# Newton steps over PSUM operands, one more unit of lag, and three routing steps moved in VectorE's order

## The chip, the cores and the metric

The kernel runs on one NeuronCore of a Trainium2 chip. Five engines work from their own in-order queues and meet through semaphores: TensorE (PE, matmuls; its weight loads are listed as PEld), VectorE (DVE), ScalarE (ACT), GpSimd (POOL) and SyncE (SP, which only issues DMAs here). The metric is the device time of one execution, the median of three runs. About 0.2% is what a measurement of this kernel can tell from no change.

## The reference, cut to what matters

The input is 8 sequences of 512 tokens with 128 channels. For every sequence the reference computes

```
qkv = x @ qkv_w.T + qkv_b                        # 16 heads of 8 channels
k, v = layernorm over the 8 channels of a head   # rsqrt(var + 1e-5)
kv   = einsum(k, v) / 512 * temperature + attn_bias
att  = einsum(q, kv) + x
x    = layernorm(x + gelu(att @ p1_w.T + p1_b) @ p2_w.T + p2_b + x)
scores = sigmoid(x @ gate_w.T) + gate_bias       # 64 experts in 8 groups
keep the 4 best groups, then the 6 best experts; comb = their scores over their sum
x = layernorm(x + shared expert + sum over experts of comb * (silu(x@eg.T) * (x@eu.T)) @ ed.T)
```

in float32. The expert part is by far the largest.

## The kernel before, in words

**Precision.** Every operand of a matmul is split into a rounded high part and a low part (`x_hi`, `x_lo` and so on); a product is three matmuls (function `three`, lines 330 to 332: high by high, low by high, high by low).

**Tiling.** A sequence is one tile of 128 channels by 512 tokens. The experts' hidden columns are cut into 33 *units* of 128 (unit 0 is the shared expert, the others hold two experts each). A *batch* is one sequence's pass over its 33 units, in steps 0 to 32. In each unit:

- PE computes gate and up (`gate_up`, six matmuls of 512 columns) into two alternating pairs of PSUM banks (units 0 and 18 use the spare banks A[0] and A[1]);
- ACT computes silu of the gate (`gate_act`, L586);
- DVE multiplies it by up from PSUM (`product`, L885, result in `work`);
- POOL multiplies by the routing weight (`scale`, L804, not for unit 0);
- ACT casts the result to the high part (`hidden_hi`, L596), DVE subtracts for the low part (`hidden_lo`, L900);
- PE multiplies both by the down weights into `y_ps` (`down`, three matmuls).

**Order.** The order is written by hand. `batch` on each engine goes through the steps; at step j ACT runs `gate_act(j)` and then `hidden_hi(j - 1)`, DVE runs `product(j)` and then `hidden_lo(j - LO_LAG)` with LO_LAG 2, and PE runs `gate_up(j)` and then `down(j - LAG)` with LAG 4. The last units of a batch are finished in the first steps of the next one. The attention part and the routing of the *next* sequence are threaded into the same batch: the tables `PE_AT`, `ACT_AT`, `DVE_AT`, `POOL_AT`, `KV_ROOTS` and `LN_ROOTS` give a place (step, side) to each piece; AHEAD is before the step's gate work, AMID between it and the hidden work, BEHIND after that.

**The pieces the change touches.**

- `rsqrt` (from L928) computes 1/sqrt(var) on DVE in 11 small instructions, each waiting for the one before: L937 (variance), L941 (first guess by integer arithmetic), then three rounds of L945, L947, L949. `kv_rstds` runs it 128 columns wide for the head norms (steps 5 to 8), `ln_rstds` 4 or 8 columns wide for the layer norms (steps 22 to 24). Its tensors `var`, `tmp` and `rs` are in SBUF. `normalise_kv` (L973) multiplies k and v by the result.
- `rest_x` (L906) makes the low part of the next sequence's x; `kv_proj` (PE, L385 to L387, step 1) needs it.
- `find_experts` (L1099) and `weigh` (L1106, L1111) end the routing; `turn_weights` (PE, L472) of the next batch's step 1 needs the tile `comb_tok` they leave.
- `take_y` (ACT, L605) copies the finished `y_ps` of the sequence before; `residual` (PE, at step LAG) waits for it.

**Loop.** Batch 0 and batch 7 are written out; batches 1 to 6 are three passes of a hardware loop with two batches each. Before batch 0 stands a *prologue*: the weights come by DMA in nine pieces, ACT and POOL split them (L750, L807 with 1408 columns), and the first sequence's attention and routing run beside that. Matmuls that nobody reads (`keep_warm`, L342) fill PE's pauses there.

Of the kernel before, what the change touches and what calls it, by code (L numbers as in the profile page):

```python
# [6 lines left out]
def post_ln_block(  # L7
# [26 lines left out]
    ALU = mybir.AluOpType  # L34
# [3 lines left out]
    NB, C, T = x_t.shape  # L38
    P = 128
    HD = 8  # L40
# [14 lines left out]
    PAD = -3.0e38  # L55
    LAG = 4
    S = 3
    R = 6
    SPARE = (0, 18)
    LO_LAG = 2  # L60


    ctx = ExitStack()
    with ctx:
        def sb(name, shape, dt=fp32):
            return ctx.enter_context(nc.sbuf_tensor(name, shape, dt))
# [64 lines left out]
        LNS = slice(NK, NK + 2 * NT)  # L131
        ssq, var, tmp, rs = [sb(n, [P, NK + 2 * NT]) for n in ("ssq", "var", "tmp", "rs")]

# [119 lines left out]
        def kn_part(t, part):  # L253
# [16 lines left out]
        ACT_AT = dict(  # L270
            split_x=(0, AHEAD), take_weights=(1, AMID), take_y=(3, BEHIND),
            square_kv_0=(2, BEHIND), square_kv_1=(3, BEHIND), split_q=(4, AMID),
# [6 lines left out]
        DVE_AT = dict(  # L279
            rest_x=(1, AHEAD), add_bias_0=(1, BEHIND), add_bias_1=(3, AHEAD),  # L280
            sum_squares_0=(3, BEHIND), sum_squares_1=(4, BEHIND), normalise_kv_0=(8, BEHIND),
# [3 lines left out]
            scores=(28, BEHIND), pick_groups=(29, BEHIND), mask_scores=(29, BEHIND),  # L285
            pick_experts=(31, AHEAD), find_experts=(32, AMID), weigh=(32, BEHIND))

# [291 lines left out]
        def _(act):  # L579
# [152 lines left out]
            def batch(b, side, first, last):  # L732
                for step in range(NS):
                    between(b, side, first, last, (step, AHEAD))
                    gate_act(b, side, first, step)
                    between(b, side, first, last, (step, AMID))
                    if step >= 1:
                        hidden_hi(b, side, step - 1)
                    elif not first:
                        hidden_hi(b - 1, 1 - side, NS - 1)  # L740
                    between(b, side, first, last, (step, BEHIND))
# [47 lines left out]
            batch(NB - 1, 1, False, True)  # L789
            hidden_hi(NB - 1, 1, NS - 1)  # L790
            take_y(NB - 1)
# [82 lines left out]
        def _(dve):  # L874
# [27 lines left out]


            def rest_x(n):
                dve.wait_ge(s["xhi"], n + 1)
                dve.tensor_tensor(x_lo[:, :], xt[:, :], x_hi[:, :], ALU.subtract)\  # L906
                    .then_inc(s["xlo"], 1)
# [19 lines left out]

            def rsqrt(call, c, means, begin, end):  # L928


                v, y, r = var[:, c], rs[:, c], tmp[:, c]
                for step in range(begin, end + 1):
                    if step > 0:
                        dve.wait_ge(s_newton, call * NEWTON + step)
                    if step == 0:
                        for cols_of, size in means:
                            last = dve.tensor_scalar(var[:, cols_of], ssq[:, cols_of], 1.0 / size,  # L937
                                                     EPS, ALU.mult, ALU.add)
                    elif step == 1:

                        last = dve.tensor_scalar(y.bitcast(i32), v.bitcast(i32), -0.5,  # L941
                                                 float(0x5f3759df), ALU.mult, ALU.add)
                    elif step % 3 == 2:

                        last = dve.scalar_tensor_tensor(r, y, -0.5, y, ALU.mult, ALU.mult)  # L945
                    elif step % 3 == 0:
                        last = dve.tensor_tensor(r, r, v, ALU.mult)  # L947
                    else:
                        last = dve.scalar_tensor_tensor(y, r, 1.5, y, ALU.add, ALU.mult)  # L949
                    last.then_inc(s_newton, 1)  # L950

            def kv_rstds(n, begin, end):

                if begin == 0:
                    dve.wait_ge(s["ksum"], 2 * n + 2)
                rsqrt(2 * n, KV, [(KV, HD)], begin, end)

            def ln_rstds(n, first, last, begin, end):


                if begin == 0 and not last:
                    dve.wait_ge(s["csq"], n + 1)
                if begin == 0 and not first:
                    dve.wait_ge(s["zsq"], n - 1)
                c = LN1 if first else LN2 if last else LNS
                rsqrt(2 * n if last else 2 * n + 1, c, [(c, C)], begin, end)

            def normalise_kv(n, half):
                dve.wait_ge(s_newton, roots_done(2 * n))
                t = slice(2 * half, 2 * half + 2)  # L970
                view = kv[:, t, :].rearrange("p t (g d) -> p (t g) d", d=HD)
                r = rs[:, 4 * half * NH:4 * (half + 1) * NH].unsqueeze(2)
                dve.tensor_tensor(view, view, r.to_broadcast([P, 4 * NH, HD]), ALU.mult)\  # L973
                    .then_inc(s["kn"], 1)
# [315 lines left out]
            dve.wait_ge(s["zsq"], NB)  # L1290
            rsqrt(2 * NB + 1, LN2, [(LN2, C)], 0, NEWTON - 1)

# [61 lines left out]
```

## Time and profile before

| what | value |
|---|---|
| median of 3 runs | 761.19 us (761.16 to 761.57) |
| the profiled execution's own time | 759.67 us |
| its span, first to last instruction | 757.9 us |
| PE busy | 682.6 us (90%) |
| DVE busy | 640.6 us (85%) |
| POOL busy | 455.8 us (60%) |
| ACT busy | 428.6 us (57%) |
| mean granted TensorE clock | 0.974 of full |

Read it in this order: the busy shares say which engine is nearest to full; the table by stretch says whether that holds in every batch; the list of waits of PE says where it is not full; the timelines of those places say which instruction ended late and why. The batches of the loop are nearly equal to each other (about 86 us each), so one of them stands for all. Busy shares of the page are averages over stages with different limits.

### The profile page before, as it was taken

To read this page: it belongs to the slowest core of one execution; us is meant where nothing else is said; L and a number is where in the kernel's file an instruction comes from. 1 tells how busy PE (TensorE), PEld (TensorE's weight loads), DVE (VectorE), ACT (ScalarE), POOL (GpSimd) and SP (SyncE) were. 2 spreads that over 40 slices of the span, in tenths; PEclk is the share of its full clock that TensorE was granted. 3 is DMA by queue.
4 is the path that set the end of the run, shared out by engine and by line. 5 is a ranking of instruction groups with operands and counts; after the bars stand their busy time and mean duration, and the time that the engine had idled before them with its cause. 6 is when DMAs were issued, how large, how long until landed. Compare 5 with 4: busy or idle time off the path is not lost.

```text
span 757.9 us, 11307 instructions
## 1 busy us (share of the span) xinstructions
PE 682.6 (90%) x3049; PEld 543.6 (72%) x3049; DVE 640.6 (85%) x1253; ACT 428.6 (57%) x867; POOL 455.8 (60%) x287
## 2 busy tenths in 40 slices
PE   7668989998998989978998989979899889999995
PEld 6546777876876777856777767857778668778883
DVE  6897998889978998869988898868988899786675
ACT  4235457654775457544665547645576647656653
POOL 4544576756665575736665567635666566757773
PEclk9898999999999999989999999989999999999998
DMA  5320000000000000000001000100000000000000
GB/s 203 115 88 1 1 12 3 2 1 1 1 28 2 0 1 1 29 2 0 1 0 29 0 0 0 28 2 0 1 0 28 0 0 0 0 16 0 1 9 20
DMA packets 7156, 11.88 MB, mean 16 GB/s; under 512 B 576, under 2 KB 4672, under 8 KB 7104
## 3 DMA queue, kind: packets, MB, share of 16 engines
q1 hardware_dynamic: 6816, 11.04, 4.4%
q10 hardware_dynamic: 288, 0.30, 0.2%
q14 instruction: 39, 0.32, 0.1%
q8 instruction: 13, 0.21, 0.1%
HBM read 9.25 MB, written 2.10 MB: 15 GB/s over the span
## 4 chain that ended last, share of the span: by engine, by line
PE 27%; issue 26%; POOL 26%; DVE 14%; ACT 4%; DVEq 1%; DMA 1%; POOLq 0%; ACTq 0%; SPq 0%
POOL work L804 25%; PE y_ps L330 3%; PE y_ps L332 3%; PE y_ps L331 3%; PE gate_ps L330 2%; PE gate_ps L331 2%; PE up_ps L332 2%; PE gate_ps L332 2%; PE up_ps L331 2%; PE up_ps L330 2%; DVE hid_lo L900 2%; DVE work L885 2%; DVE tmp L945 1%; POOL kn L807 1%; DVE tmp L947 1%
## 5 line engine op out<-in xcount | busy, mean ns | idle before, releaser
L804 POOL TENSOR_TENSOR work<-work,comb 128x512 f32<-128x512 f32 x255 | 410.7, 1618 | 254.4 <-DVE work L885 250.4
L596 ACT CAST hid_hi<-work 128x512 fp32r<-128x512 f32 x264 | 164.2, 622 | 199.4 <-POOL work L804 195.4
L900 DVE TENSOR_TENSOR hid_lo<-work,hid_hi 128x512 fp32r<-128x512 f32 x264 | 242.8, 920 | 0.0
L885 DVE TENSOR_TENSOR work<-work,up_ps 128x512 f32<-128x512 f32 x248 | 169.4, 683 | 71.0 <-ACT work L586 62.1
L586 ACT ACTIVATE work<-gate_ps 128x512 f32<-128x512 f32 x248 | 147.9, 596 | 49.3 <-PE gate_ps L332 48.8
L330 PE MATMUL y_ps<-hid_hi,moe_hi 128*128 128x512 f32 x264 | 108.3, 410 | 17.1 <-ACT hid_hi L596 17.1
L332 PE MATMUL y_ps<-hid_hi,moe_lo 128*128 128x512 f32 x264 | 104.7, 396 | 0.0
L331 PE MATMUL y_ps<-hid_lo,moe_hi 128*128 128x512 f32 x264 | 103.2, 391 | 0.0
L330 PE MATMUL gate_ps<-xn_hi,moe_hi 128*128 128x512 f32 x248 | 98.6, 398 | 0.0
L332 PE MATMUL gate_ps<-xn_hi,moe_lo 128*128 128x512 f32 x248 | 98.3, 396 | 0.0
L332 PE MATMUL up_ps<-xn_hi,moe_lo 128*128 128x512 f32 x248 | 98.1, 395 | 0.0
L330 PE MATMUL up_ps<-xn_hi,moe_hi 128*128 128x512 f32 x248 | 97.8, 394 | 0.0
L331 PE MATMUL gate_ps<-xn_lo,moe_hi 128*128 128x512 f32 x248 | 97.8, 394 | 0.0
L331 PE MATMUL up_ps<-xn_lo,moe_hi 128*128 128x512 f32 x248 | 97.6, 393 | 0.0
L330 PEld LDWEIGHTS y_ps<-hid_hi,moe_hi 128*128 128x128 f32 x264 | 49.6, 188 | 39.3 <-ACT hid_hi L596 28.4
L332 PEld LDWEIGHTS y_ps<-hid_hi,moe_lo 128*128 128x128 f32 x264 | 49.6, 188 | 11.3
L330 PEld LDWEIGHTS up_ps<-xn_hi,moe_hi 128*128 128x128 f32 x248 | 46.8, 189 | 12.2 <-DVE work L885 1.9
L331 PEld LDWEIGHTS y_ps<-hid_lo,moe_hi 128*128 128x128 f32 x264 | 49.7, 188 | 7.9
L331 PEld LDWEIGHTS up_ps<-xn_lo,moe_hi 128*128 128x128 f32 x248 | 46.9, 189 | 10.7
L331 PEld LDWEIGHTS gate_ps<-xn_lo,moe_hi 128*128 128x128 f32 x248 | 46.9, 189 | 10.5
L332 PEld LDWEIGHTS gate_ps<-xn_hi,moe_lo 128*128 128x128 f32 x248 | 46.9, 189 | 10.3
L332 PEld LDWEIGHTS up_ps<-xn_hi,moe_lo 128*128 128x128 f32 x248 | 46.9, 189 | 10.0
(179 smaller groups left out, 906.0 us busy)
## 6 DMA issues: line engine op xcount, KB each, us to landing
work<-moe_w_in SPq DMA_DIRECT2D x9, 704.0 KB, 4.3
xt<-x_t_in SPq DMA_DIRECT2D x8, 256.0 KB, 2.7
out<-z_out SPq DMA_DIRECT2D x8, 256.0 KB, 2.3
shared<-proj_in SPq DMA_DIRECT2D x1, 352.0 KB, 3.0
row<-rows_in ACTq DMA_DIRECT2D x1, 288.0 KB, 6.0
col<-cols_in ACTq DMA_DIRECT2D x1, 7.0 KB, 3.2
```

Of the source, the lines that this page charges most:

```text
L330: pe.matmul(out, w_hi, m_hi, start=start, stop=False)
L331: pe.matmul(out, w_hi, m_lo, start=False, stop=False)
L332: return pe.matmul(out, w_lo, m_hi, start=False, stop=stop)
L586: act.activation(silu[step % S], banks(side, step)[0][:, :], ACT.Silu)\
L596: act.copy(hid_hi[k][:, :], hid[k]).then_inc(s_hhi, 1)
L804: pool.tensor_tensor(hid[k], hid[k], comb[:, :], ALU.mult).then_inc(s_scaled, 1)
L807: pool.tensor_tensor(out, whole, hi, ALU.subtract).then_inc(done, 1)
L885: dve.tensor_tensor(hid[slot(side, step)], silu[step % S], banks(side, step)[1][:, :], ALU.mult).then_inc(s_prod, 1)
L900: dve.tensor_tensor(hid_lo[step % S][:, :], hid[k], hid_hi[k][:, :], ALU.subtract)\
L945: last = dve.scalar_tensor_tensor(r, y, -0.5, y, ALU.mult, ALU.mult)
L947: last = dve.tensor_tensor(r, r, v, ALU.mult)
```

## The change

Four edits, made together:

1. The Newton steps of `rsqrt` take their variance and their two products from a spare PSUM bank (A[0] for the head norms, A[2] for the layer norms, A[0] at the very end) instead of `var` and `tmp` in SBUF; the running guess stays in SBUF. The three instructions of a round are reordered so that each has one operand in PSUM and one in SBUF. The final result of the head norms stays in PSUM, and `normalise_kv` reads it there. The number of instructions is the same.
2. The cast to the high part runs two units behind the gate instead of one (HI_LAG), the low part three instead of two (LO_LAG), the down projection five instead of four (LAG). After the last batch ACT finishes two casts, DVE three low parts, PE five down projections (before: one, two, four). `take_y` and with it `residual` go one step later.
3. In DVE's order `rest_x` goes from before step 1's product to before step 0's low part, `find_experts` from behind step 32's product to before it, and `weigh` likewise from behind the last low part.
4. `pick_experts` changes its name of place, and stands where it stood.

```diff
-    LAG = 4
+    LAG = 5
...
-    LO_LAG = 2
+    HI_LAG, LO_LAG = 2, 3
...
-        ssq, var, tmp, rs = [sb(n, [P, NK + 2 * NT]) for n in ("ssq", "var", "tmp", "rs")]
+        ssq = sb("ssq", [P, NK + 2 * NT])
+        rs = sb("rs", [P, NK + 2 * NT])
...
-            split_x=(0, AHEAD), take_weights=(1, AMID), take_y=(3, BEHIND),
+            split_x=(0, AHEAD), take_weights=(1, AMID), take_y=(4, BEHIND),
...
-            pick_experts=(31, AHEAD), find_experts=(32, AMID), weigh=(32, BEHIND))
+            pick_experts=(30, BEHIND), find_experts=(31, BEHIND), weigh=(32, AHEAD))
...
-                    if step >= 1:
-                        hidden_hi(b, side, step - 1)
+                    if step >= HI_LAG:
+                        hidden_hi(b, side, step - HI_LAG)
                     elif not first:
-                        hidden_hi(b - 1, 1 - side, NS - 1)
+                        hidden_hi(b - 1, 1 - side, NS + step - HI_LAG)
...
+            kv_rs = A[0][:, NK:2 * NK]
...
-            def rsqrt(call, c, means, begin, end):
-                v, y, r = var[:, c], rs[:, c], tmp[:, c]
+            def rsqrt(call, c, size, room, result, begin, end):
+                w = c.stop - c.start
+                v, p, r = [room[:, i * NK:i * NK + w] for i in range(3)]
+                y = rs[:, c]
...
                     elif step % 3 == 2:
-                        last = dve.scalar_tensor_tensor(r, y, -0.5, y, ALU.mult, ALU.mult)
+                        last = dve.tensor_tensor(p, v, y, ALU.mult)
                     elif step % 3 == 0:
-                        last = dve.tensor_tensor(r, r, v, ALU.mult)
+                        last = dve.scalar_tensor_tensor(r, p, -0.5, y, ALU.mult, ALU.mult)
                     else:
-                        last = dve.scalar_tensor_tensor(y, r, 1.5, y, ALU.add, ALU.mult)
+                        last = dve.scalar_tensor_tensor(result if step == NEWTON - 1 else y, r, 1.5,
+                                                        y, ALU.add, ALU.mult)
...
-                rsqrt(2 * n, KV, [(KV, HD)], begin, end)
+                rsqrt(2 * n, KV, HD, A[0], kv_rs, begin, end)
...
-                r = rs[:, 4 * half * NH:4 * (half + 1) * NH].unsqueeze(2)
+                r = kv_rs[:, 4 * half * NH:4 * (half + 1) * NH].unsqueeze(2)
```

**Place 1: DVE at steps 5 and 6 of a batch, where the head norms' Newton steps begin** (`work` is a product's result, `hid_lo0` to `hid_lo2` and `hid_hi2` to `hid_hi4` the buffers of single units, `a_ps0` is bank A[0]). Before:

```order
L885 TENSOR_TENSOR work<-work,up_ps0 128x512
L937 TENSOR_SCALAR var<-ssq 128x128
L900 TENSOR_TENSOR hid_lo0<-work,hid_hi3 128x512
L941 TENSOR_SCALAR rs<-var 128x128
L945 SCALAR_TENSOR_TENSOR tmp<-rs 128x128
L947 TENSOR_TENSOR tmp<-tmp,var 128x128
L885 TENSOR_TENSOR work<-work,up_ps1 128x512
L949 SCALAR_TENSOR_TENSOR rs<-tmp,rs 128x128
L900 TENSOR_TENSOR hid_lo1<-work,hid_hi4 128x512
```

With the change:

```order
L887 TENSOR_TENSOR work<-work,up_ps0 128x512
L942 TENSOR_SCALAR a_ps0<-ssq 128x128
L902 TENSOR_TENSOR hid_lo2<-work,hid_hi2 128x512
L945 TENSOR_SCALAR rs<-a_ps0 128x128
L949 TENSOR_TENSOR a_ps0<-a_ps0,rs 128x128
L951 SCALAR_TENSOR_TENSOR a_ps0<-a_ps0,rs 128x128
L887 TENSOR_TENSOR work<-work,up_ps1 128x512
L953 SCALAR_TENSOR_TENSOR rs<-a_ps0,rs 128x128
L902 TENSOR_TENSOR hid_lo0<-work,hid_hi3 128x512
```

The Newton steps stand in the same places among products and low parts; the low part between them is that of one unit earlier, and `var` and `tmp` have become `a_ps0`.

**Place 2: DVE at the end of a batch, steps 31 and 32, and the first product of the next** (`left`, `top_inv`, `picked` and `comb_tok` are the routing's tiles). Before:

```order
L885 TENSOR_TENSOR work<-work,up_ps1 128x512
L900 TENSOR_TENSOR hid_lo2<-work,hid_hi5 128x512
L885 TENSOR_TENSOR work<-work,up_ps0 128x512
L1044 MEMSET held 128x1
L1099 MATCH_REPLACE left<-top,masked 128x66 x4
L1101 RECIPROCAL top_inv<-top_sum 128x4
L900 TENSOR_TENSOR hid_lo0<-work,hid_hi0 128x512
L1106 TENSOR_TENSOR picked<-masked,left 128x256
L1111 TENSOR_TENSOR comb_tok<-picked,top_inv 128x512
L1284 UNCONDITIONAL_BRANCH
```

With the change:

```order
L887 TENSOR_TENSOR work<-work,up_ps1 128x512
L902 TENSOR_TENSOR hid_lo1<-work,hid_hi4 128x512
L1053 MEMSET held 128x1
L1108 MATCH_REPLACE left<-top,masked 128x66 x4
L1110 RECIPROCAL top_inv<-top_sum 128x4
L1115 TENSOR_TENSOR picked<-masked,left 128x256
L1120 TENSOR_TENSOR comb_tok<-picked,top_inv 128x512
L887 TENSOR_TENSOR work<-work,up_ps0 128x512
L902 TENSOR_TENSOR hid_lo2<-work,hid_hi5 128x512
L1293 UNCONDITIONAL_BRANCH
```

The product and the low part of step 32 now stand behind `comb_tok` and not before it; both ends are followed by the branch into the next batch.

**Place 3: ACT at steps 1 to 3 of batch 0** (`gate_ps0`, `gate_ps1` are the two gate banks). Before:

```order
L586 ACTIVATE work<-gate_ps0 128x512
L601 COPY comb<-a_ps2 128x512
L596 CAST hid_hi0<-work 128x512
L586 ACTIVATE work<-gate_ps1 128x512
L596 CAST hid_hi1<-work 128x512
L641 ACTIVATE shared<-kv_room 128x512
```

With the change:

```order
L587 ACTIVATE work<-gate_ps0 128x512
L602 COPY comb<-a_ps2 128x512
L587 ACTIVATE work<-gate_ps1 128x512
L597 CAST hid_hi0<-work 128x512
L642 ACTIVATE shared<-kv_room 128x512
L587 ACTIVATE work<-gate_ps0 128x512
```

Each cast stands one gate activation later in ACT's queue.

## Rows read from the trace of the kernel before

**Rows 1.** Busy time by stretch, columns as named; one batch of the loop

```profile
core 0: us, PE busy (x) PEld busy (x) DVE busy (x) ACT busy (x) POOL busy (x), PEclk, DMA share, GB/s
160.00:246.00 86.00, 80.09 (x366) 63.50 (x365) 76.39 (x151) 51.39 (x108) 52.90 (x33) 1.00 0.02 7
```

**Rows 2.** Waits of the whole run: total us, times, longest us

```profile
PE y_ps L330 <- ACT hid_hi L596: 17.1, 23, 1.7
PE a_ps L472 <- DVE comb_tok L1111: 13.5, 8, 3.4
PE a_ps L404 <- DVE kn L979: 12.7, 8, 5.8
PE a_ps L385 <- DVE x_lo L906: 9.3, 6, 3.5
PE a_ps L453 <- ACT kv_room L677: 6.3, 1, 6.3
```

**Rows 3.** Timeline of DVE, batch 2, steps 5 to 10: start us, duration us

```profile
251.78 0.68 DVE L900 TENSOR_TENSOR hid_lo<-work,hid_hi 128x512 fp32r<-128x512 f32 x1
252.38 1.32 DVE L941 TENSOR_SCALAR rs<-var 128x128 int32<-128x128 int32 x1
...
255.07 1.81 DVE L900 TENSOR_TENSOR hid_lo<-work,hid_hi 128x512 fp32r<-128x512 f32 x1
...
265.29 1.19 DVE L973 TENSOR_TENSOR kv_room<-kv_room,rs 128x512 f32<-128x512 f32 x1
266.40 1.77 DVE L900 TENSOR_TENSOR hid_lo<-work,hid_hi 128x512 fp32r<-128x512 f32 x1
```

**Rows 4.** Timeline of POOL in the same steps

```profile
251.80 1.81 POOL L804 TENSOR_TENSOR work<-work,comb 128x512 f32<-128x512 f32 x1 [0.67 <-DVE work L885]
255.03 1.30 POOL L804 TENSOR_TENSOR work<-work,comb 128x512 f32<-128x512 f32 x1 [1.42 <-DVE work L885]
```

**Rows 5.** Timeline of PE, batch 2, steps 13 and 22; idle before and releaser bracketed

```profile
271.61 1.18 PE L404 MATMUL a_ps<-kn 128*128 128x258 f32 x8 [0.98 <-DVE kn L979]
...
295.08 0.66 PE L446 MATMUL a_ps<-ident,kv_room 128*128 128x128 f32 x4 [0.23 <-ACT kv_room L662]
```

**Rows 6.** Timeline of DVE in the layer norm's Newton steps, batch 2

```profile
299.54 1.28 DVE L945 SCALAR_TENSOR_TENSOR tmp<-rs 128x8 f32<-128x8 f32 x1
```

**Rows 7.** Timeline, DVE and PE, from batch 1 to batch 2

```profile
235.83 1.52 DVE L900 TENSOR_TENSOR hid_lo<-work,hid_hi 128x512 fp32r<-128x512 f32 x1
...
238.47 0.66 PE L472 MATMUL a_ps<-ident,comb_tok 128*128 128x128 f32 x4 [1.60 <-DVE comb_tok L1111]
...
239.53 0.68 DVE L906 TENSOR_TENSOR x_lo<-xt,x_hi 128x512 fp32r<-128x512 f32 x1
...
240.49 0.38 PE L385 MATMUL a_ps<-proj_hi,x_hi 128*128 128x256 f32 x1 [0.66 <-DVE x_lo L906]
```

**Rows 8.** Timeline, DVE and PE, from batch 2 to 3, over the loop's branch

```profile
327.03 0.69 DVE L885 TENSOR_TENSOR work<-work,a_ps 128x512 f32<-128x512 f32 x1 [2.59 <-ACT work L586]
...
329.16 0.57 PE L385 MATMUL a_ps<-proj_hi,x_hi 128*128 128x256 f32 x1 [3.32 <-DVE x_lo L906]
```

**Rows 9.** Timeline of DVE, prologue: Newton steps of both norms

```profile
14.75 3.21 DVE L947 TENSOR_TENSOR tmp<-tmp,var 128x128 f32<-128x128 f32 x1
...
18.64 0.29 DVE L947 TENSOR_TENSOR tmp<-tmp,var 128x128 f32<-128x128 f32 x1
...
46.66 3.19 DVE L937 TENSOR_SCALAR var<-ssq 128x4 f32<-128x4 f32 x1
49.88 0.17 DVE L941 TENSOR_SCALAR rs<-var 128x4 int32<-128x4 int32 x1
50.09 3.04 DVE L945 SCALAR_TENSOR_TENSOR tmp<-rs 128x4 f32<-128x4 f32 x1
```

**Rows 10.** Page, costliest groups: busy us, mean ns of one

```profile
L885 DVE TENSOR_TENSOR work<-work,up_ps 128x512 f32<-128x512 f32 x248 | 169.4, 683 | 71.0 <-ACT work L586 62.1
```

**Rows 11.** Timeline of DVE, batch 2, step 12: a PSUM operand with a scalar

```profile
271.39 0.74 DVE L918 SCALAR_TENSOR_TENSOR q_lo<-a_ps,col,q_hi 128x512 fp32r<-128x512 f32 x1
```

**Rows 12.** Timeline of DVE at the end of the last batch

```profile
746.59 1.89 DVE L900 TENSOR_TENSOR hid_lo<-work,hid_hi 128x512 fp32r<-128x512 f32 x3
```

More of the change, by code:

```diff
@@ L279, in post_ln_block @@
         DVE_AT = dict(
-            rest_x=(1, AHEAD), add_bias_0=(1, BEHIND), add_bias_1=(3, AHEAD),
+            rest_x=(0, AMID), add_bias_0=(1, BEHIND), add_bias_1=(3, AHEAD),
             sum_squares_0=(3, BEHIND), sum_squares_1=(4, BEHIND), normalise_kv_0=(8, BEHIND),
@@ L789, in _ @@
             batch(NB - 1, 1, False, True)
-            hidden_hi(NB - 1, 1, NS - 1)
+            for step in range(NS - HI_LAG, NS):
+                hidden_hi(NB - 1, 1, step)
             take_y(NB - 1)
@@ L935, in rsqrt @@
                     if step == 0:
-                        for cols_of, size in means:
-                            last = dve.tensor_scalar(var[:, cols_of], ssq[:, cols_of], 1.0 / size,
-                                                     EPS, ALU.mult, ALU.add)
+                        last = dve.tensor_scalar(v, ssq[:, c], 1.0 / size, EPS, ALU.mult, ALU.add)
                     elif step == 1:
@@ L943, in rsqrt, with ln_rsqrt @@
                     elif step % 3 == 2:
-                        last = dve.scalar_tensor_tensor(r, y, -0.5, y, ALU.mult, ALU.mult)
+                        last = dve.tensor_tensor(p, v, y, ALU.mult)
                     elif step % 3 == 0:
-                        last = dve.tensor_tensor(r, r, v, ALU.mult)
+                        last = dve.scalar_tensor_tensor(r, p, -0.5, y, ALU.mult, ALU.mult)
                     else:
-                        last = dve.scalar_tensor_tensor(y, r, 1.5, y, ALU.add, ALU.mult)
+                        last = dve.scalar_tensor_tensor(result if step == NEWTON - 1 else y, r, 1.5,
+                                                        y, ALU.add, ALU.mult)
                     last.then_inc(s_newton, 1)
+            def ln_rsqrt(call, c, room, begin, end):
+                rsqrt(call, c, C, room, rs[:, c], begin, end)
             def kv_rstds(n, begin, end):
@@ L965, in ln_rstds @@
                 c = LN1 if first else LN2 if last else LNS
-                rsqrt(2 * n if last else 2 * n + 1, c, [(c, C)], begin, end)
+                ln_rsqrt(2 * n if last else 2 * n + 1, c, A[2], begin, end)
             def normalise_kv(n, half):
@@ L1290, in _ @@
             dve.wait_ge(s["zsq"], NB)
-            rsqrt(2 * NB + 1, LN2, [(LN2, C)], 0, NEWTON - 1)
+            ln_rsqrt(2 * NB + 1, LN2, A[0], 0, NEWTON - 1)
             dve.wait_ge(s_newton, roots_done(2 * NB + 1))
```

## The prediction

> **What bounds the kernel now.** I read the page's busy shares first, then the busy time of one batch, then PE's waits, then the timelines of the places where PE waits. In a batch of the loop PE is busy for 80.1 of 86 us [rows 1]; no other engine comes near, so a batch is worth what PE's waits are worth. The list of waits names four that return in the batches: for the high or low part of a unit (17.1 us in 23 waits), for `comb_tok` (13.5), for the low part of k and v (12.7) and for `x_lo` (9.3) [rows 2]. The first is put down to ACT's cast, but the cast it needs was long done; the semaphore that comes last is that of DVE's `hidden_lo`. All four therefore end in DVE. A fifth wait, 6.3 us, occurs once, in the prologue, for ACT's scaling by the first layer norm's result [rows 2].
>
> The DVE timeline shows why DVE is late. `hidden_lo` takes 0.68 us when it starts before POOL's `scale`, and 1.81 when POOL started 0.04 us ahead of it [rows 3, 4]: it then ends only about half a microsecond after POOL's 1.30. The same happens to the Newton steps with both tensors in SBUF: L941 takes 1.32 beside POOL, where it took 0.17 alone and narrower in the prologue; L945 with 8 columns takes 1.28 [rows 3, 6, 9]. The product, with one operand in PSUM, averages 683 ns over 248 [rows 10]: it is never held. So in this trace a VectorE instruction with two SBUF tensors, or a copy-like one from SBUF to SBUF, waits for a running GpSimd instruction, and one with a PSUM operand does not.
>
> **The change part by part.** *The price of a PSUM operand.* The trace has no VectorE instruction that writes PSUM, so a Newton step's extra cost is bounded by the nearest rows. From below, a product with a PSUM operand (683 ns) costs the same as a free `hidden_lo` (0.68): 0 [rows 3, 10]; a gain below nothing is excluded, since the same elements are streamed. From above, a round trip that doubles the free step: +0.29 [rows 9]. The nearest row is `q_lo`, which reads PSUM and applies a scalar, 0.74 against 0.68: I take +0.05 a step [rows 3, 11].
>
> The Trainium skill (Perfetto Trace Analysis, Optimizing Scalar/DVE Operations) gives a VectorE instruction about 60 ns of access overhead on SBUF and about 125 ns on PSUM, which speaks against this edit. The products of this trace do not show it. By that rule the step would cost 65 ns more, an estimate, and the sum below would end near 743 instead of 740.6.
>
> *Newton steps in the prologue.* There POOL splits weights in long instructions. L947 took 3.21 where a free one takes 0.29, a loss of 2.92; in the layer norm L937 took 3.19 and L945 3.04 where 0.17 is the free time, a loss of 3.02 and 2.87 [rows 9]. All three stand on the chain that leads to the first sequence's k and v, and to PE's 6.3 us wait. With PSUM operands they are not held; 22 steps cost 22 x 0.05 = 1.1. Gain 8.8 - 1.1 = 7.7. What is late next is POOL's and ACT's weight splitting, but its last two pieces wait in ACT's queue behind the same chain and move with it.
>
> *Head norms, steps 5 to 10 of batches 0 to 6.* Here most of the stall only changes its seat. In steps 6 to 8 a Newton step still stands between product and `hidden_lo`, POOL still starts first, and `hidden_lo` still takes 1.8. In step 5 `hidden_lo` now wins by 0.02 us (251.78 against 251.80) and L941 pays [rows 3, 4]; with a first step that goes to PSUM, `hidden_lo` will lose and L941 go free: no gain. What does go is the hold of `normalise_kv`'s second half, 1.19 against 0.68, so 0.5, and of the `hidden_lo` behind it (1.77 against 0.68, so 1.1) I count 0.75, because it now comes as POOL ends and not just after POOL's next start [rows 3]. Less 10 x 0.05: 0.75 a batch, 7 x 0.75 = 5.3. Bounds: -0.3 (all moves to other low parts, and the steps cost 0.08 each) and 1.6. This shortens PE's waits for the low parts and for k and v in step 13 (0.98) [rows 5].
>
> *Lag.* PE's down projection and DVE's low part move together, so PE's distance to DVE stays two steps, and by itself the lag frees no PE wait. What it frees is ACT: a cast no longer keeps the next gate activation waiting for POOL. In step 22 the centred tensor is copied behind such a cast, and PE waits 0.23 for it [rows 5]; this goes. In the layer norm the 1.28 of L945 passes to the next `hidden_lo`, yet the Newton steps now run beside POOL: I count 0.2, the time of two free steps less their price, with bounds of -0.3 and 0.6. Together 7 x 0.4 = 2.8 (rounded down).
>
> *Routing and `x_lo` at the six turns between batches that have both, and the seventh.* PE waits 1.60 for `comb_tok` and 0.66 for `x_lo` [rows 7]. Ahead of `comb_tok` go a product (0.68) and a `hidden_lo` (1.52) [rows 7, 10]; `picked` will now meet POOL, about 0.3. So `comb_tok` comes 1.9 earlier and the 1.60 is gone. But the displaced product of unit 32 and low part of unit 29 follow, then product 0, then `x_lo`: from `comb_tok` (238.4, just ahead of PE's 238.47, less 1.9 is 236.5) three slots of 0.6 to 238.3, and there POOL's `scale` of unit 32, itself held by the low part, runs to about 239.0. `x_lo` ends near 239.6, now at 240.21: PE gains 0.6 in all, at four turns 2.4. At the two turns over the loop's branch DVE stands idle for 2.59 and PE for 3.32 [rows 8]; the branch stays, DVE ends its batch about 0.45 earlier and `x_lo` moves up one slot of 0.6: 1.05 each, 2.1. The last turn has no `x_lo`; 1.6 less a wait of 0.4 for the low part of unit 29: 1.2. Sum 5.7, with bounds of 2 (the low part of unit 29 keeps PE waiting as long as `comb_tok` did) and 12 (both waits gone).
>
> *End.* One more low part, 0.63 (1.89 for three) [rows 12], stands behind the last product, which ACT releases about 0.3 earlier; 11 Newton steps cost 0.55. Loss 0.9.
>
> *Sum.* 7.7 + 5.3 + 2.8 + 5.7 - 0.9 = 20.6 against the profiled execution's 759.67, which gives 739.1. The median of the runs shown is 761.19, 1.5 more, so 740.6 on its scale.
>
> **The rivals.**
>
> 1. *The hold only changes its seat everywhere in the batches.* Head norms and layer norms give nothing: 20.6 - 8.1 = 12.5, 748.7. For it: each POOL start is followed by some low part that it can hold. Against it: the Newton steps that run during a hold are work done.
> 2. *The prologue's gain is hidden.* The weight pieces, split by ACT and POOL in order, end as late as now: 20.6 - 7.7 = 12.9, 748.3. Against it: PE's 6.3 us wait names ACT's scaling, behind the Newton steps, not a weight.
> 3. *DVE comes clear of POOL.* If changed starts let the low parts win as in 251.78 against 251.80, half of the four returning waits (52.6 us together) goes, 26.3, beside the prologue's 7.7 less 0.9: 33, 728. Against it: the Newton step still stands ahead of the low part.
> 4. *Slower: dependent steps through PSUM are dear.* Each Newton step waits for the one before, which wrote PSUM. On the paths above lie 22 + 70 + 56 + 11 = 159 of them; the gain is used up at 0.05 + 20.6 / 159 = 0.18 us a step. At 0.25, still within the bound of 0.29, the time is 740.6 + 159 x 0.2 = 772. For it: no row shows such a write. Against it: reads cost 0 to 0.05.
>
> **How the numbers follow.** Forecast 0.45 (own range 734 to 746), rival 1 0.19, rival 2 0.09, rival 3 0.17, rival 4 0.07, within 0.2% 0.03. About 0.2% is what a measurement here can tell from no change. Faster: 0.45 + 0.19 + 0.09 + 0.17 = 0.90; within 0.2% 0.03; slower 0.07. The range runs from 727, just past rival 3's value, to 753, past rivals 1 and 2; it leaves out rival 4, no change, and the far part of rival 3.
>
> **What would show it.** In the profile after: no Newton step of the prologue over 0.5 us, and the layer norm's scaling there about 7 us earlier; the Newton steps of 128 columns near 0.34 (over 0.45 speaks for rival 4); low parts of 1.8 us still in steps 5 to 8; no wait of PE for `comb_tok`, but a short one in front of the down projection that follows. The forecast is wrong if PE's waits for the low parts vanish (rival 3), if they stay in full (rival 1), or if the first batch starts as late as now (rival 2).

## The result, and the profile after

| | before | after |
|---|---|---|
| median | 761.34 us (761.16 to 761.57) | 712.37 us (710.89 to 713.85) |
| ratio, 95% interval | | 0.9357 (0.9336 to 0.9378) |
| the profiled execution, its span | 759.67, 757.9 us | 713.85, 712.1 us |
| mean granted TensorE clock in it | 0.974 | 0.983 |

(Medians of four runs each; the three runs of before known ahead of the prediction had 761.19.) The change saves 49 us, 6.4%. The forecast was 740.6: the direction was right, but the gain was more than twice the 20.6 us of the sum, and the time lies below the range's lower end of 727.

The page of after: busy times, then the costliest groups (busy, mean ns of one, idle time ahead of them and what ended most of it).

```profile
PE 673.6 (95%) x3049; PEld 543.5 (76%) x3049; DVE 619.9 (87%) x1253; ACT 424.6 (60%) x867; POOL 457.5 (64%) x287
...
L902 DVE TENSOR_TENSOR hid_lo<-work,hid_hi 128x512 fp32r<-128x512 f32 x264 | 255.9, 970 | 0.0
L587 ACT ACTIVATE work<-gate_ps 128x512 f32<-128x512 f32 x248 | 149.2, 602 | 154.1 <-PE gate_ps L333 153.2
L887 DVE TENSOR_TENSOR work<-work,up_ps 128x512 f32<-128x512 f32 x248 | 169.1, 682 | 47.4 <-ACT work L587 27.9
L597 ACT CAST hid_hi<-work 128x512 fp32r<-128x512 f32 x264 | 163.6, 620 | 23.4 <-POOL work L806 22.1
```

The same two ACT groups on the page of before:

```profile
L596 ACT CAST hid_hi<-work 128x512 fp32r<-128x512 f32 x264 | 164.2, 622 | 199.4 <-POOL work L804 195.4
...
L586 ACT ACTIVATE work<-gate_ps 128x512 f32<-128x512 f32 x248 | 147.9, 596 | 49.3 <-PE gate_ps L332 48.8
```

The reader should see two things. ACT's idle time has moved: 195.4 us ahead of the cast, waiting for POOL, have become 22.1, and the gate activation now waits for PE, which is the engine that should set the pace. And a low part takes *longer* on average than before (970 ns against 920): the low parts are held by GpSimd more, not less, and the kernel is faster all the same. (VectorE's busy time as a whole falls from 640.6 to 619.9 us, as the held Newton steps of [rows 9] and the held `normalise_kv` of [rows 3] are gone.)

PE's waits in after, to be read against [rows 2]:

```profile
PE a_ps L405 <- DVE kn L988: 6.4, 8, 1.6
PE y_ps L331 <- ACT hid_hi L597: 5.6, 8, 0.9
PE a_ps L386 <- DVE x_lo L910: 5.6, 6, 1.8
PE a_ps L473 <- DVE comb_tok L1120: 4.0, 1, 4.0
```

The wait for `comb_tok` is left only in the prologue, once; that for the high part has fallen from 17.1 to 5.6, that for k and v from 12.7 to 6.4, that for `x_lo` from 9.3 to 5.6.

*Where the time went.* The first transpose of `comb_tok` on PE marks the end of the prologue and then each turn between batches, 238.47 in [rows 7] for example. Between these marks, and from the last one to the end of the span, in us:

| profiled execution of | prologue | batch 0 | plain batch | batch with loop turn (two) | last batch and end |
|---|---|---|---|---|---|
| before | 70.8 | 81.5 | 86.0 | 90.7, 91.1 | 79.7 |
| lag alone | 70.4 | 79.9 | 83.7 | 87.8, 87.7 | 79.2 |
| lag and moves | 70.3 | 80.6 | 82.9 | 84.3, 84.3 | 79.0 |
| after (lag, moves, Newton) | 61.5 | 77.9 | 81.6 | 84.3, 82.8 | 79.4 |

There are four plain batches; the two with a loop turn took some 5 us longer in before, so its batches were less alike than the text ahead of the prediction says. The 45.8 us between the profiled executions of before and after are thus 9.3 in the prologue, 3.6 in batch 0, 17.9 in four plain batches, 14.7 in the two with a loop turn, and 0.3 at the end. The busy times of one plain batch, from mark to mark, answer to [rows 1]:

```profile
core 0: us, PE busy (x) PEld busy (x) DVE busy (x) ACT busy (x) POOL busy (x), PEclk, DMA share, GB/s
220.90:302.40 81.50, 79.40 (x366) 64.03 (x365) 74.84 (x150) 50.94 (x108) 53.02 (x34) 1.00 0.03 8
```

PE's busy time is what it was, within 0.8 us; its pauses in a plain batch fell from 5.9 to 2.1 us.

### The profile page after: what moved, and what is told of

The parts are those of the page before. It is cut to its first block, busy times and chain, and to the rows that moved or that the text cites. A ratio compares the mean times of both kernels' runs of the same rounds, so it can differ in the third digit from the quotient of the medians.

```text
span 712.1 us, 11325 instructions
## 1 busy us (share of the span) xinstructions
PE 673.6 (95%) x3049; PEld 543.5 (76%) x3049; DVE 619.9 (87%) x1253; ACT 424.6 (60%) x867; POOL 457.5 (64%) x287
## 4 chain that ended last, share of the span: by engine, by line
PE 59%; POOL 15%; issue 13%; DVE 9%; ACT 2%; DMA 1%; DVEq 0%; POOLq 0%; SPq 0%; ACTq 0%
POOL work L806 15%; PE y_ps L331 6%; PE y_ps L333 6%; PE y_ps L332 6%; PE gate_ps L331 5%; PE gate_ps L332 5%; PE up_ps L331 5%; PE gate_ps L333 5%; PE up_ps L333 5%; PE up_ps L332 5%; PE a_ps L331 1%; PE a_ps L333 1%; PE a_ps L332 1%; DVE hid_lo L902 1%; DVE work L887 1%
## 5 line engine op out<-in xcount | busy, mean ns | idle before, releaser
L902 DVE TENSOR_TENSOR hid_lo<-work,hid_hi 128x512 fp32r<-128x512 f32 x264 | 255.9, 970 | 0.0
L597 ACT CAST hid_hi<-work 128x512 fp32r<-128x512 f32 x264 | 163.6, 620 | 23.4 <-POOL work L806 22.1
L331 PE MATMUL y_ps<-hid_hi,moe_hi 128*128 128x512 f32 x264 | 106.8, 405 | 6.6 <-ACT hid_hi L597 5.6
```

The costliest lines, as they stand in the source:

```text
L331: pe.matmul(out, w_hi, m_hi, start=start, stop=False)
L597: act.copy(hid_hi[k][:, :], hid[k]).then_inc(s_hhi, 1)
L902: dve.tensor_tensor(hid_lo[step % S][:, :], hid[k], hid_hi[k][:, :], ALU.subtract)\
```

## The experiments

Each experiment's time is compared with runs of before in the same round, whose median was 759.2 to 759.7, where the round of the result had 761.34; a difference between two rounds, as any to after's 712.37, is therefore uncertain by about 2 us. The ratios are to before of the same round.

Theory A: the edits work as the prediction had it, each on its own wait, and the lag on next to nothing. Theory B: ACT's queue, held by a cast that waits for POOL, is a second bound just beneath VectorE, and the lag removes it.

### Each edit alone, and lag with moves

The diffs are those parts of the change: for *newton* all that concerns `rsqrt`, for *lag* the three lags, `take_y` and the casts, for *moves* the three places in VectorE's table.

> The kernel before with the first edit alone: Newton steps over spare PSUM banks, lags and VectorE's order as before. Between the two traces the start of batch 0 came 9.3 us earlier, and each later batch lost some 4.4 us of PE's waits. Theory A (the hold of VectorE by GpSimd only changes its seat inside a batch, as the prediction had it): 9.3 from the prologue and 0.75 a batch in seven batches, 5.3, so about 746.7; low parts of 1.8 us still in steps 5 to 8, ACT's wait for GpSimd's scaling still near 195 us. Theory B (the Newton steps were what made the low parts late, and with them the routing's end): 9.3 and most of the 4.4 a batch, 30 or more, so 730 or less, with PE's wait for the high part at no more than half of 17.1 us. Theory C (PSUM steps cost as much as they save in the batches): 752.

Measured: 752.73 us, ratio 0.990 (0.9881 to 0.9919).

> The kernel before with the second edit alone: cast two, low part three, down projection five units behind. Theory A (PE's distance to VectorE is unchanged, so the lag frees only what stands behind a waiting cast, 0.4 a batch): 758 or more. Theory B (the cast no longer stops the next gate activation, so products and low parts start earlier and meet GpSimd elsewhere): ACT's wait for GpSimd falls from 195 us to under 40, VectorE's wait ahead of the product falls from 71 us to under 50, and each batch gains 1.5 to 3 us: 740 to 750.

Measured: 742.76 us, ratio 0.9784 (0.9761 to 0.9806).

> The kernel before with the third edit alone: the low part of x, the expert search and the weighing earlier in VectorE's order. Theory A (as the prediction had it: comb_tok is on time but the low part of x comes only a little earlier, 0.6 at a plain turn, 1.05 at a loop turn, 1.2 at the last): 755.5. Theory B (the whole wait of 1.8 for comb_tok goes, and nothing takes its place): 1.8 at each of seven turns, 12.6, and the loop turns a little more: 746 to 749.

Measured: 751.15 us, ratio 0.9887 (0.986 to 0.9913).

> The changed kernel with the Newton steps as before (both operands in SBUF): lag and moves together. If the edits simply add, its gain is that of the lag alone and of the moves alone together, and the rest up to 712.4 is what the first edit alone gives. If PE's waits are shared (each of them ends behind whichever of several late instructions is last), the gain is smaller than that sum, and the first edit is worth more on top of these two than by itself. Theory A of the prediction's terms: 752; theory B: 722 to 735, with 9.3 of the remaining distance in the prologue.

Measured: 730.93 us, ratio 0.9625 (0.9597 to 0.9653).

The lag is the largest single part, 16.8 us where I had 2.8 for it and the layer norm together; ACT's wait for POOL falls from 195.4 to 12.9 us, as theory B had it. Lag and moves add, and a little more (25.2 from the two alone, 28.6 together), but Newton doesn't: alone it gives 6.8, though the prologue alone becomes 9.2 shorter (61.6), and on top of lag and moves 18.6. So alone it loses something in the batches. The time is that of theory C, but not for its reason, as the steps in PSUM are nearly as short as in SBUF. Its trace shows what it is, in ACT's and VectorE's rows around step 11 and PE's of step 13:

```profile
437.58 0.63 ACT L597 CAST hid_hi<-work 128x512 fp32r<-128x512 f32 x1 [2.72 <-POOL work L805]
438.11 0.62 ACT L647 CAST kn<-kv_room 128x512 fp32r<-128x512 f32 x1
438.63 0.59 ACT L587 ACTIVATE work<-gate_ps 128x512 f32<-128x512 f32 x1
439.25 0.69 DVE L886 TENSOR_TENSOR work<-work,up_ps 128x512 f32<-128x512 f32 x1 [1.06 <-ACT work L587]
...
442.86 1.20 PE L405 MATMUL a_ps<-kn 128*128 128x258 f32 x8 [1.89 <-DVE kn L987]
```

VectorE has its `normalise_kv` done early, as forecast, and then stands idle for 1.06: the gate activation for its next product sits in ACT's queue behind a cast that waited 2.72 for POOL. PE's wait for k and v grows from 0.98 [rows 5] to 1.89. In before the cast waited just as long there, but unseen, because VectorE was still busy with the held instructions of [rows 3]. After has the gate activation ahead of the cast:

```profile
246.43 0.60 ACT L587 ACTIVATE work<-gate_ps 128x512 f32<-128x512 f32 x1 [0.23 <-PE gate_ps L333]
247.94 0.62 ACT L597 CAST hid_hi<-work 128x512 fp32r<-128x512 f32 x1 [0.90 <-POOL work L806]
...
252.01 0.72 PE L405 MATMUL a_ps<-kn 128*128 128x258 f32 x4 [0.67 <-DVE kn L988]
```

Moves alone left `comb_tok` no wait in the batches, as both theories had it, but the low part that was put behind it became late in its place:

```profile
PE y_ps L330 <- DVE hid_lo L900: 3.6, 6, 0.6
```

These are the six turns. At a plain turn PE's 1.60 for `comb_tok` and 0.66 for `x_lo` [rows 7] became 0.61 ahead of the down projection that follows and 0.84 for `x_lo`, 0.8 less, and 0.8 is what the plain batches gained (1.9 in the first of them). The time lies between the values of the two theories.

### Which half of the lag

The kernel before with the cast alone moved:

```diff
-    LO_LAG = 2
+    HI_LAG, LO_LAG = 2, 2
```

and with low part and down projection alone moved:

```diff
-    LAG = 4
+    LAG = 5
...
-    LO_LAG = 2
+    HI_LAG, LO_LAG = 1, 3
```

> The kernel before with only the cast moved one unit further behind (two units; low part two and down projection four behind, as before). Theory of the cast: what the lag gave (16.8 us for the whole second edit) came from ScalarE, whose queue was held by a cast waiting for GpSimd's scaling, so that the next gate activation, the product behind it and all that follows on VectorE came late; then this alone gives most of it, 742 to 748, with ScalarE's wait for GpSimd falling from 195 us to under 40. Theory of the distance: the gain came from low part and down projection standing one unit further behind; then this gives nothing or, since the low part now follows its cast in the same step, costs a little: 758 to 768.

Measured: 754.72 us, ratio 0.9943 (0.9926 to 0.9959).

> The kernel before with low part three and down projection five units behind, and the cast one unit behind as before. Theory of the cast: no gain, 757 to 761, ScalarE's wait for GpSimd stays near 195 us and PE's wait for comb_tok near 13.5. Theory of the distance: 742 to 748.

Measured: 759.74 us, ratio 0.9994 (0.9973 to 1.0016).

The cast by itself gives 4.8, which neither theory expected; the other half gives nothing, as the theory of the cast had it; both give 16.8. The waits of the cast alone show the rest:

```profile
ACT hid_hi L596 <- POOL work L805: 15.1, 27, 0.9
...
DVE hid_lo L901 <- ACT hid_hi L596: 14.1, 22, 1.2
```

ACT is free of POOL, but now 22 low parts wait for their cast, which comes in the same step. The extra step for low part and down projection frees nothing itself; it keeps the cast's gain. The two halves are one edit.

### Taking parts back out of the changed kernel

First the lag: once all of it is left out, once only the cast goes back:

```diff
-    HI_LAG, LO_LAG = 2, 3
+    HI_LAG, LO_LAG = 1, 3
```

> The changed kernel without the second edit (Newton steps over PSUM and the three moves, lags as before). Alone, the two edits gave 6.8 and 8.4 us. Theory A (inside the batches, what VectorE saves is given back while ScalarE's queue is held by casts that wait for GpSimd): their gains no more than add, 743 to 747, so that the lag is worth 30 or more on top of them, twice its 16.8 alone. Theory B (each edit removes its own waits): 712.4 + 16.8 = 729.

Measured: 742.86 us (739.37 to 745.6), ratio 0.9796 (0.9768 to 0.9824).

> The changed kernel with the cast alone back at one unit behind (low part three and down projection five units behind, as changed). Theory A (it is the cast in ScalarE's queue, not the distance of low part and down projection): nearly all that the second edit is worth on top of the others is gone again, 740 to 746, with ScalarE's wait for GpSimd back at 150 us or more. Theory B (the distance counts as much): 720 to 732.

Measured: 736.39 us (731.12 to 740.25), ratio 0.9716 (0.9688 to 0.9743).

On top of the other two edits the lag is worth 30.5 us, as theory A had it, and 24 of them go when the cast alone goes back. In that second experiment the median lies between the two theories' values, and the runs spread over the edges of both, so the cast is most of the edit but the distance of the low part is not shown to be nothing. In both kernels ACT's wait for POOL is back (194.8 and 195.7 us) and so is PE's for k and v (13.7 and 14.2, against 6.4 in after).

Then the Newton steps, of the layer norms and of the head norms, on a spare tile in SBUF:

```diff
-                ln_rsqrt(2 * n if last else 2 * n + 1, c, A[2], begin, end)
+                ln_rsqrt(2 * n if last else 2 * n + 1, c, room_sb, begin, end)
```

> The changed kernel with the layer norms' Newton steps on a spare tile in SBUF (their order and number as changed; the head norms stay in PSUM). In the prologue two of them were held for 3.02 and 2.87 us before the change: if that hold is due to the operands' place, it returns, 718.3 from this alone; in each batch one step was held (1.28 against 0.17), of which PE would see 0 to 0.5, so 718 to 722 in all. If instead the prologue's steps had become short because another order stands beside them, nothing changes: 712.

Measured: 719.86 us, ratio 0.9482 (0.9466 to 0.9498), inside the range expected if the operands' place is the cause.

```diff
-            kv_rs = A[0][:, NK:2 * NK]
+            kv_rs = room_sb[:, NK:2 * NK]
...
-                rsqrt(2 * n, KV, HD, A[0], kv_rs, begin, end)
+                rsqrt(2 * n, KV, HD, room_sb, kv_rs, begin, end)
```

> The changed kernel with the head norms' Newton steps and their result on a spare tile in SBUF (the layer norms' stay in PSUM). Theory A: with the casts out of the way a batch gets back in full what VectorE saves in steps 5 to 10, 1.3 us a batch as the difference between lag with moves (82.9 a batch) and all three edits (81.6); since the layer norms gave nothing inside the batches, all of it is the head norms'. So 712.4 + 2.9 in the prologue + 7 x 1.3 = 724.4, with PE's wait for the low part of k and v back near 1.2 a batch and that for the high part near 2.3. Theory B (the steps only matter in the prologue): 715.3.

Measured: 725.63 us, ratio 0.9555 (0.9536 to 0.9574).

With the layer norms back in SBUF the prologue's two held steps return, at the sizes of [rows 9] (timeline of VectorE, then the same two steps in after):

```profile
42.77 3.20 DVE L943 TENSOR_SCALAR room_sb<-ssq 128x4 f32<-128x4 f32 x1
46.01 0.17 DVE L946 TENSOR_SCALAR rs<-room_sb 128x4 int32<-128x4 int32 x1
46.21 3.04 DVE L950 TENSOR_TENSOR room_sb<-room_sb,rs 128x4 f32<-128x4 f32 x1
```

```profile
44.18 0.16 DVE L942 TENSOR_SCALAR a_ps<-ssq 128x4 f32<-128x4 f32 x1
44.37 0.16 DVE L945 TENSOR_SCALAR rs<-a_ps 128x4 int32<-128x4 int32 x1
44.57 0.17 DVE L949 TENSOR_TENSOR a_ps<-a_ps,rs 128x4 f32<-128x4 f32 x1
```

The prologue ends 6.2 later (67.7 against 61.5), and a plain batch keeps its 81.6: the layer norms' part is the prologue's alone. (Of the 6.2, 2.2 come back in batch 0, 75.8 against 77.9: its start in after has a granted clock of 0.50 from 60.5 to 66.5, and here full clock.) With the head norms in SBUF the prologue ends 1.9 later, and a plain batch takes 83.0: 1.4 a batch; the time is 1.2 us above theory A's value.

Last the moves, `rest_x` back to (1, AHEAD), and then `find_experts` and `weigh` back:

```diff
-            pick_experts=(30, BEHIND), find_experts=(31, BEHIND), weigh=(32, AHEAD))
+            pick_experts=(31, AHEAD), find_experts=(32, AMID), weigh=(32, BEHIND))
```

> The changed kernel with the low part of x back before step 1's product. Theory A: it ends one low part (0.6) later, at the six turns that have one: 3.6, so 716; PE's wait for it rises from 5.6 us by about as much. Theory B: another wait of PE ends at the same time, and nothing changes: 712.

Measured: 717.60 us, ratio 0.9441 (0.9421 to 0.9461).

> The changed kernel with the expert search and the weighing back behind step 32's product and low part. Theory A: PE's wait for comb_tok comes back as it is in the kernel with the lag alone, 0.5 to 0.7 at each of seven turns, and the low part of x, which follows, comes later too: 717 to 720. Theory B (with low parts that are less late the search is early enough in either place): 712.

Measured: 718.70 us, ratio 0.9467 (0.9438 to 0.9496).

Both moves earn something, close to theory A's values. PE's wait for `x_lo` rises from 5.6 to 9.2 us in the first, by the 3.6 expected; in the second that for `comb_tok` rises from 4.0 to 7.2. At a plain turn the first is worth 0.5 to 0.6, the second only 0.1, since there the wait for `x_lo` shrinks as that for `comb_tok` comes back; most of the second's gain is at the loop turns, where the longest wait for `x_lo` goes from 1.8 to 2.7.

### A version that beats both

The low parts of 1.8 in steps 5 to 8 stayed, as forecast, because a Newton step between product and low part lets POOL start first. Now that these steps can run beside POOL, they need not stand there:

```diff
-        KV_ROOTS = {(5, AMID): (0, 0), (5, BEHIND): (1, 2), (6, AHEAD): (3, 3), (6, AMID): (4, 4),
...
+        KV_ROOTS = {(5, BEHIND): (0, 2), (6, BEHIND): (3, 5), (7, BEHIND): (6, 8),
+                    (8, BEHIND): (9, 10)}
+        LN_ROOTS = {(22, BEHIND): (0, 3), (23, BEHIND): (4, 8), (24, AHEAD): (9, 10)}
```

> The changed kernel with its Newton steps moved, in steps 5 to 8 and 22 to 24, from between product and low part to behind the low part. The theory is that the low part of 1.8 us loses to GpSimd only because a Newton step stands ahead of it and lets the scaling start first. Then it starts right behind the product, takes 0.69, the steps run free beside GpSimd, and PE's waits for the high part (1.2 a batch) and part of that for k and v (0.9 a batch) go: 8 to 14 us in seven batches, 698 to 705. The rival: the hold goes to the next instruction with two operands in SBUF or GpSimd is held instead and its results come late: 709 to 714.

Measured: 696.53 us, ratio 0.9183 (0.916 to 0.9206).

Timeline of VectorE and POOL in step 6 of this kernel, then of VectorE at the same place in after:

```profile
230.53 0.69 DVE L885 TENSOR_TENSOR work<-work,up_ps 128x512 f32<-128x512 f32 x1 [0.38 <-PE up_ps L331]
231.13 0.69 DVE L900 TENSOR_TENSOR hid_lo<-work,hid_hi 128x512 fp32r<-128x512 f32 x1
231.29 1.68 POOL L804 TENSOR_TENSOR work<-work,comb 128x512 f32<-128x512 f32 x1 [0.86 <-DVE work L885]
231.73 0.29 DVE L949 SCALAR_TENSOR_TENSOR a_ps<-a_ps,rs 128x128 f32<-128x128 f32 x1
232.06 0.29 DVE L951 SCALAR_TENSOR_TENSOR rs<-a_ps,rs 128x128 f32<-128x128 f32 x1
```

```profile
236.25 0.68 DVE L887 TENSOR_TENSOR work<-work,up_ps 128x512 f32<-128x512 f32 x1
236.85 0.28 DVE L953 SCALAR_TENSOR_TENSOR rs<-a_ps,rs 128x128 f32<-128x128 f32 x1
237.05 1.81 DVE L902 TENSOR_TENSOR hid_lo<-work,hid_hi 128x512 fp32r<-128x512 f32 x1
```

The low part starts 0.16 ahead of POOL and takes 0.69; the Newton steps run at 0.29 in the middle of POOL's 1.68, and VectorE even waits for PE. PE's wait for the high part is gone from the batches but for one of 0.9, and a plain batch takes 79.3. The gain over after is 15.8 us, above the 8 to 14 expected (13 by the two ratios). The Trainium skill (SBUF — State Buffer, Who interferes with whom) says that a VectorE instruction with at most one input in SBUF, outside the modes that use two ports, does not contend with GpSimd, that one with two inputs in SBUF contends with a GpSimd instruction that reads SBUF, and that the order of issue decides who is held; 0.29 beside a running POOL, and 0.69 or 1.81 by who came first, agree.

What is left are the waits for `x_lo` at the turns. The last kernel gives PE the gate and up of step 2 to do in that time:

```diff
-            turn_weights=(1, AMID), kv_proj_0=(1, BEHIND), q_proj=(3, AMID), kv_proj_1=(2, AMID),
+            turn_weights=(1, AMID), kv_proj_0=(2, AMID), q_proj=(3, AMID), kv_proj_1=(2, AMID),
...
-            square_kv_0=(2, BEHIND), square_kv_1=(3, BEHIND), split_q=(4, AMID),
+            square_kv_0=(3, AMID), square_kv_1=(3, BEHIND), split_q=(4, AMID),
...
-            rest_x=(0, AMID), add_bias_0=(1, BEHIND), add_bias_1=(3, AHEAD),
+            rest_x=(0, AMID), add_bias_0=(2, BEHIND), add_bias_1=(3, AHEAD),
```

> The kernel of the experiment before the last three (Newton steps behind the low part, 696.5 us) with the next sequence's first k and v projection one place later on TensorE, from behind step 1's down projection to the middle of step 2, and VectorE's bias and ScalarE's square of it moved along. Theory: the wait for the low part of x, 0.7 at four turns and 1.9 at two, goes, since TensorE has step 2's gate and up to do meanwhile: 6 us, 690.5. Rival: what follows the projection (bias, squares, Newton steps, k and v's low part, step 13) becomes late instead and the wait shows up there: 694 to 698; or VectorE's bias, which now waits for TensorE in step 2, holds the low part behind it: over 697.

Measured: 691.11 us, ratio 0.9096 (0.9079 to 0.9114). A plain batch takes 78.5, PE's wait for `x_lo` falls from 5.7 to 0.9 us, and no wait of the batches takes its place. This is 21.3 us below after (20 by the two ratios).

## Why the prediction missed, point by point

**What bounded the kernel:** right in the main. Of the 45.8 us between the profiled executions 36.8 are PE's idle time; the four waits I named shrank, and the prologue's 6.3 us for ACT's scaling. The other 9.0 are PE's busy time, with the same 3049 matmuls (682.6 to 673.6 us), 4.2 of them in the two batches with a loop turn. But I read each of them to one cause, VectorE, and ACT's 195.4 us behind POOL were not in my argument.

**The step that failed** is in the part on the lag: "by itself the lag frees no PE wait. What it frees is ACT", which I then priced at one place, step 22, 0.23, and 0.4 a batch with the layer norm, 2.8 in all. Measured were 16.8 alone and 30.5 on top of the other edits. The step 22 wait did go, but with the lag alone PE's wait for `comb_tok` also falls, from 13.5 to 7.0 us. The mechanism, a cast that keeps the next gate activation waiting, is in my sentence; what I did not follow is that the next product waits for that activation, and with it whatever stands behind it on VectorE, the routing's end above all. VectorE's idle time ahead of the product was 71.0 us in before, 62.1 of it until ACT's activation [rows 10]; with the lag alone the page has

```profile
L886 DVE TENSOR_TENSOR work<-work,up_ps 128x512 f32<-128x512 f32 x248 | 169.1, 682 | 46.9 <-ACT work L586 26.0
```

The longest such wait in batch 2 of before is ahead of step 28's product:

```profile
308.31 0.62 ACT L596 CAST hid_hi<-work 128x512 fp32r<-128x512 f32 x1 [0.81 <-POOL work L804]
308.84 1.27 ACT L624 ACTIVATE z_out<-z_out,rs 128x128 f32<-128x128 f32 x4
310.02 0.57 ACT L586 ACTIVATE work<-gate_ps 128x512 f32<-128x512 f32 x1
...
310.62 0.69 DVE L885 TENSOR_TENSOR work<-work,up_ps 128x512 f32<-128x512 f32 x1 [1.71 <-ACT work L586]
```

From there to `comb_tok` VectorE does not pause, so what it lost here reaches PE, whose wait behind `comb_tok` at this turn is 1.61. In the kernel with the lag alone the same product waits 0.32, no cast near it waits for POOL, and the turn reads

```profile
317.59 0.66 PE L472 MATMUL a_ps<-ident,comb_tok 128*128 128x128 f32 x4 [0.54 <-DVE comb_tok L1112]
```

Alone, the lag gives 2.3 in a plain batch: 1.07 of it here, 0.23 in step 22, 0.4 from a wait for the high part that is gone, and 0.6 in PE's busy time (80.25 to 79.69). The 62.1 us stood in [rows 10], and I used that row only for the product's duration.

**Head norms:** forecast 0.75 a batch, measured 1.4 (83.0 against 81.6), and only with the lag; without it 0.4 (86.0 against 85.6), and 0.3 with the moves (85.2 against 84.9). The steps read as forecast: in step 5 the low part now loses (1.81) and the Newton step goes free, `normalise_kv`'s second half is 0.68, the low part behind it 0.69. That this reaches PE in full needs the cast out of the way.

**Prologue:** forecast 7.7, measured 9.3; 6.2 of it from the layer norm, where I had 5.9 less 0.55. No step there is over 0.30. I charged 1.1 for PSUM operands, and they cost about 0.2: from the first of the wide steps to the last it is 3.31 us, in before 6.05 with a hold of 2.92; for the narrow ones 2.00, in before 1.99 without the holds. Of the wide steps, the products run free in PSUM as in SBUF:

```profile
14.30 0.30 DVE L949 TENSOR_TENSOR a_ps<-a_ps,rs 128x128 f32<-128x128 f32 x1
14.63 0.30 DVE L951 SCALAR_TENSOR_TENSOR a_ps<-a_ps,rs 128x128 f32<-128x128 f32 x1
14.96 0.29 DVE L953 SCALAR_TENSOR_TENSOR rs<-a_ps,rs 128x128 f32<-128x128 f32 x1
```

0.33 from start to start and 0.30 long, where the free step in SBUF of [rows 9] is 0.29. The two steps ahead of them, variance and first guess, became longer, in before 0.23 each and in after 0.29:

```profile
13.90 0.23 DVE L937 TENSOR_SCALAR var<-ssq 128x128 f32<-128x128 f32 x1
```

```profile
13.64 0.29 DVE L942 TENSOR_SCALAR a_ps<-ssq 128x128 f32<-128x128 f32 x1
```

At 128x4 every step that is not held takes 0.16 to 0.17 in either place. The Trainium skill's figures (Perfetto Trace Analysis, Optimizing Scalar/DVE Operations) would make every step some 65 ns longer in PSUM, an estimate; only those two wide steps agree, and for the rest the measurement decides.

**Layer norms inside the batches:** forecast 0.2, measured 0 (81.6 with them in SBUF).

**Turns:** forecast 0.6 at a plain turn; moves alone gave mostly 0.8, taken back from after they cost 0.5 to 0.6 and 0.1. That term was nearly right. At a loop turn I had 1.05. There the excess over a plain batch fell from 4.7 and 5.1 to 2.8 and 1.2; in the kernel with lag and moves to 1.4 twice. A part of that is TensorE's clock, told below, which my sum did not have.

**End:** forecast -0.9, measured +0.3 from the last mark to the end.

**The rivals:** rival 1 is out, since the head norms do pay, though without the lag its picture was nearly right; rival 2 is out, since the prologue's gain came in full. The short wait that I expected ahead of the down projection behind `comb_tok` came with the moves alone (0.6 at six turns), not with the lag. Rival 3, VectorE clear of POOL, came nearest in time (728), but not for its reason: low parts are held more than before. What it describes is the kernel with the steps behind the low part. Rival 4, dear PSUM steps, is out.

The range ended just past rival 3's 728. Two things lay outside it: the lag alone gave 14 us more than its term, and no case had two edits that together give what neither gives alone. That second part was 15 us: the three alone sum to 32, together they give 47 to 49. Newton alone stayed below its two terms (6.8, where 7.7 and 5.3 were counted); the lag and the joint effect made up for that several times over.

## What to carry to other kernels

When an in-order queue waits long for another engine (here ACT for POOL, 195 us), look at what stands *behind* the waiting instruction before calling that idle time free: it is the next bound, and it takes back what is won on the engine above it. Edits that lift two such bounds are worth measuring together, since each alone shows only a part (32 us in sum here, 47 together). And where one of two engines must wait, put the instruction that can be held directly behind its input, and those that can't be held after it.

## What the hardware showed

*A wait of PE may cost twice.* In the kernel with Newton alone, PE's 1.9 us wait for k and v was followed in some batches by a stretch at the lower clock level of 1.2 GHz, here after the waits that ended at 177.07 and 265.50:

```profile
177.07 1.21 PE L405 MATMUL a_ps<-kn 128*128 128x258 f32 x8 [1.87 <-DVE kn L987]
...
265.50 1.20 PE L405 MATMUL a_ps<-kn 128*128 128x258 f32 x8 [1.88 <-DVE kn L987]
```

```profile
core 0: us, PE busy (x) PEld busy (x) DVE busy (x) ACT busy (x) POOL busy (x), PEclk, DMA share, GB/s
...
179.00:181.00 2.00, 2.00 (x8) 1.60 (x8) 2.00 (x5) 0.62 (x1) 2.00 (x2) 0.50 0.00 0
...
267.50:270.00 2.50, 2.50 (x10) 2.02 (x9) 2.50 (x6) 0.62 (x1) 2.50 (x2) 0.50 0.00 0
```

These two batches took 87.0 and 88.5 us (the second has another such stretch near 234, behind its turn), others with the same wait and no such stretch 85.6; so the wait alone does not settle it, and what does is not shown. Batch 0 has one too (0.50 from 93.5 to 96), and batches 0 to 2 are the ones in which that kernel was slower than before: a part of what Newton alone lost. In before, both loop turns, with waits of some 1.6 and 3.4 close together ([rows 8] for the first), lie beside such a stretch, and PE is busy for some 2 us more in those batches than in a plain one (before, a plain batch, then the next, with the loop turn, and the stretch itself):

```profile
238.50:324.50 86.00, 80.23 (x366) 63.60 (x366) 76.35 (x150) 49.75 (x104) 52.95 (x33) 1.00 0.02 7
324.50:415.10 90.60, 82.09 (x365) 65.16 (x365) 76.60 (x151) 53.40 (x111) 52.86 (x33) 0.96 0.02 6
...
327.00:333.00 6.00, 3.84 (x12) 3.36 (x13) 3.79 (x6) 1.50 (x3) 1.58 (x1) 0.50 0.00 1
```

In after one of the two loop turns has it (0.50 from 306 to 309), in the kernel with lag and moves neither.

*VectorE and PSUM.* A chain of dependent products of 128x128 that write and read PSUM runs at the pace of one in SBUF (0.33 from start to start), and beside a running GpSimd instruction it runs undisturbed: in the kernel with the steps behind the low part, three of them, 0.29 to 0.30 each, begin and end inside POOL's 1.68 us of step 6.
